# GNN kernel: exact-thirds biases, split sums in layer 1, and a re-ordered layer 0

## The diff under test

- A bias is split into three bf16 parts whose sum is the fp32 value. The parts lie in partitions 0, 32 and 64 of a table `brow` (128 partitions, zero elsewhere), and a bias product is one bf16 product of a table of ones `onesb` (128 by 128) with 128 or 256 columns of `brow`. Layer 0's two biases are added up ahead. The preparation makes the table from biases that are loaded to all partitions.
- In layer 1 the bias of W2 through W3 goes the same way; the indicator row becomes a full table `indr` in bf16.
- In layer 1 a group's sums are split into two fp32r halves: ScalarE writes 4097 times the sum, VectorE makes from it, in three operations, the high and the low half; `halves_to_nodes` spreads both with fp32r products. The node one-hot is declared fp32r.
- In layer 0: `NU` is 8, the sums stand one tile step later (`LAG0 = 1`), `halves_added` stands 8 steps behind `halves_kept` in place of 1, and the offsets of a block's end differ.
- In layer 2 VectorE and ScalarE wait for layer 1's last add before they begin.

```
-    NU = 4
+    NK = 4
+    NU = 8
+        onesb = sb("onesb", [P, P], BF)
+        brow = sb("brow", [P, 7 * P], BF)
...
+            e.tensor_tensor(bias[:, 0:128], bias[:, 0:128], bneigh[:, :], ALU.add).then_inc(s_third_v, 1)
+            e.wait_ge(s_third_a, 1)
+            e.tensor_tensor(brest, bias, bup[:, :], ALU.subtract).then_inc(s_third_v, 1)
+            e.wait_ge(s_third_a, 2)
+            e.wait_ge(s_clear, 1)
+            e.wait_ge(s_third_v, 2)
+            e.tensor_tensor(brow[64:65, :], brest[64:65, :], bmid[64:65, :], ALU.subtract).then_inc(s_third_v, 1)
...
+            e.wait_ge(s_b2w3, 1)
+            e.activation(bias[:, 640:896], BO[:, 0:256], ACT.Copy).then_inc(s_prep_a, 1)
+            e.wait_ge(s_prep_a, 1)
+            e.wait_ge(s_third_v, 1)
+            e.activation(bup[:, :], bias, ACT.Copy).then_inc(s_third_a, 1)
+            e.wait_ge(s_third_v, 2)
+            e.activation(bmid[:, :], brest, ACT.Copy).then_inc(s_third_a, 1)
+            e.wait_ge(s_clear, 1)
+            e.activation(brow[0:1, :], bias[0:1, :], ACT.Copy).then_inc(s_prep_a, 1)
+            e.activation(brow[32:33, :], brest[32:33, :], ACT.Copy).then_inc(s_prep_a, 1)
...
+            LAG0 = 1
-                g, i = q // GT - 1, q % GT
+                g, i = (q - LAG0) // GT - 1, (q - LAG0) % GT
...
-                GT, (8, 14, 20, 26, 32, 33, 34, 35, 36, 42, 48, 54, 60, 62), GT, 64)
+                GT + LAG0, (10, 12, 16, 22, 32, 33, 34, 43, 44, 45, 49, 54, 59, 61), GT, 64)
...
-                    e.matmul(o[:, 0:128], ones[:, :], rows[:, 0:128], start=False, stop=False)
-                    e.matmul(o[:, 0:128], ones[:, :], rows[:, 128:256], start=False, stop=True).then_inc(s_lin0, 1)
+                    e.matmul(o[:, 0:128], onesb[:, :], brow[:, 0:128], start=False, stop=True).then_inc(s_lin0, 1)
...
-                    if q - 1 in KEEPS0:
-                        halves_added(e, d0, KEEPS0[q - 1])
+                    if q - 8 in KEEPS0:
+                        halves_added(e, d0, KEEPS0[q - 8])
...
-                        q = e.matmul(om, b2w3[:, c], indr[:, :], start=False, stop=True)
+                        q = e.matmul(om, brow[:, 640 + m * P:640 + (m + 1) * P], indr[:, :], start=False, stop=True)
...
+            def sums_scaled(e, s):
+                e.wait_ge(s_sum1, END[s] + 1)
+                if s >= 2:
+                    e.wait_ge(s_kept1, 3 * s - 4)
+                e.activation(over1[0:SL, s % 2, :], SUM[s % 2][0:SL, 0:384], ACT.Copy, bias=0.0, scale=SPLIT).then_inc(
+                    s_scaled1, 1)
+            def sums_kept(e, s):
+                o, u, hi, lo = SUM[s % 2][0:SL, 0:384], over1[0:SL, s % 2, :], held1[0:SL, s % NK, 0, :], held1[0:SL, s % NK, 1, :]
+                e.wait_ge(s_scaled1, s + 1)
+                e.tensor_tensor(u, u, o, ALU.subtract).then_inc(s_kept1, 1)
+                e.wait_ge(s_kept1, 3 * s + 1)
+                if s >= NK:
+                    e.wait_ge(s_add1, B1[s - NK] + 1)
+                e.scalar_tensor_tensor(out=hi, in0=o, scalar=SPLIT, in1=u, op0=ALU.mult, op1=ALU.subtract).then_inc(s_kept1, 1)
+                e.wait_ge(s_kept1, 3 * s + 2)
+                e.tensor_tensor(lo, o, hi.bitcast(F32), ALU.subtract).then_inc(s_kept1, 1)
+            def halves_to_nodes(e, b):
+                e.wait_ge(s_node1, SHI[b] + 1)
+                e.wait_ge(s_kept1, 3 * (SHI[b] + 1))
+                if b:
+                    e.wait_ge(s_mean1, 2 * b)
+                for s in range(SLO[b], SHI[b] + 1):
+                    c = (b - B0[s]) * P
+                    for h in range(2):
+                        m = e.matmul(acc1(b, 384), oh2[0:SL, s % ND, c:c + P], held1[0:SL, s % NK, h, :],
+                                     start=s == SLO[b] and h == 0, stop=s == SHI[b] and h == 1)
+                m.then_inc(s_add1, 1)
...
+                    if q - 1 in KEEPS1:
+                        sums_kept(e, KEEPS1[q - 1])
...
-                        keep(e, KEEPS1[q], 384, s_sum1, s_add1, s_kept1, B1[max(0, KEEPS1[q] - ND)] + 1)
+                        sums_scaled(e, KEEPS1[q])
...
-                        add_nodes(e, b, 384, 0, s_node1, s_kept1, 1, s_mean1, 2, s_add1)
+                        halves_to_nodes(e, b)
...
-                    e.matmul(o[:, 0:128], ones[:, :], rows[:, 640:768], start=False, stop=True).then_inc(s_lin2, 1)
+                    e.matmul(o[:, 0:128], onesb[:, :], brow[:, 512:640], start=False, stop=True).then_inc(s_lin2, 1)
```

More of the change, by code:

```diff
@@ L226, in build @@
         s_xhi, s_xlo = (sem(f"s_x{n}") for n in ("hi", "lo"))
+        s_clear, s_third_v, s_third_a, s_b2w3 = (sem(f"s_{n}") for n in ("clear", "third_v", "third_a", "b2w3"))
         s_prep_v, s_prep_t, s_prep_a = (sem(f"s_prep_{n}") for n in "vta")
@@ L248, in build @@
         hflat = hs[:, :, :].rearrange("p a b -> p (a b)")
+        bias, brest = (hflat[:, 3 * NT + i * 7 * P:3 * NT + (i + 1) * 7 * P] for i in range(2))
         d_cur, d_nxt, d_head = (hflat[:, i * NT:(i + 1) * NT].bitcast(I32) for i in range(3))
@@ L397, in prep_tensor @@
             e.wait_ge(s_w, W_ALL)
+            e.matmul(BO[:, 0:256], cols[:, 0:1].broadcast_to([P, P]), w3[:, 1, :], start=True, stop=False)
+            e.matmul(BO[:, 0:256], cols[:, 1:2].broadcast_to([P, P]), w3[:, 2, :], start=False, stop=True).then_inc(s_b2w3, 1)
             for m in range(2):
@@ L408, in prep_tensor @@
                 e.matmul(bank[4][:, m:m + 1], w3c[:, m * P:(m + 1) * P], u0[:, :], start=True, stop=False)
-                e.matmul(bank[4][:, m:m + 1], rows[0:1, 768 + m * P:768 + (m + 1) * P], ones[0:1, 0:1], start=False,
+                e.matmul(bank[4][:, m:m + 1], b3r[0:1, m * P:(m + 1) * P], onec[0:1, 0:1], start=False,
                          stop=True).then_inc(s_prep_t, 1)
@@ L554, in add_nodes @@
                     c = (b - B0[s]) * P
-                    m = e.matmul(acc1(b, w), oh2[0:SL, s % ND, c:c + P], held[0:SL, s % ND, c0:c0 + w], start=s == SLO[b],
+                    m = e.matmul(acc1(b, w), oh2f[0:SL, s % ND, c:c + P], held[0:SL, s % ND, c0:c0 + w], start=s == SLO[b],
                                  stop=s == SHI[b])
@@ L741, in tensor_post0 @@
                     e.matmul(o[:, 0:256], xT[:, 0, :], w1x[:, :], start=True, stop=False)
-                    e.matmul(o[:, 0:256], ones[:, :], rows[:, 256:512], start=False, stop=True).then_inc(s_p0, 1)
+                    e.matmul(o[:, 0:256], onesb[:, :], brow[:, 128:384], start=False, stop=True).then_inc(s_p0, 1)
             def pool0(e):
@@ L901, in tensor_post1 @@
                     e.matmul(o[:, 0:128], hT[:, 1, :], w4[:, 1, :], start=False, stop=False)
-                    e.matmul(o[:, 0:128], ones[:, :], rows[:, 512:640], start=False, stop=True).then_inc(s_lin1, 1)
+                    e.matmul(o[:, 0:128], onesb[:, :], brow[:, 384:512], start=False, stop=True).then_inc(s_lin1, 1)
                 elif k == 11:
@@ L1730, in any_order @@
             on(V).memset(row[:, 128:129], 1.0).then_inc(s_tick, 16)
-            blocks(8, 37, block0)
+            blocks(8, 36, block0)
             blocks(11, 39, block1)
```

74 lines of the change are left out of this document (36 added, 38 removed).

## What the kernel has to compute

```
x = layernorm(x + L0(x))   # x @ Wself.T + bself + mean_in(x[src]) @ Wneigh.T + bneigh
x = layernorm(x + L1(x))   # h = relu([x[src], e] @ W1 + b1) @ W2 + b2;  agg = mean_in(h)
                           # relu([x, agg, u] @ W3 + b3) @ W4 + b4
x = layernorm(x + L2(x))   # sums over in-edges of [x, e @ We + be][src], plus self; relu(. @ W1 + b1) @ W2 + b2
x = layernorm(x + L3(x))   # graph attention with 4 heads, softmax over in-edges, layernorm, relu
```

## The kernel as it stood

| | us |
|---|---|
| median of three runs | 6639.68 |
| profiled execution, its own time | 6636.24 |
| its span, first to last instruction | 6634.6 |
| TensorE matmuls busy (modelled ends) | 5003.7 |
| GpSimd busy | 3128.5 |
| VectorE busy | 2693.4 |
| ScalarE busy | 2014.0 |
| mean granted clock of TensorE, share of full speed | 0.854 |

### One profiled run, no edit

The page is one execution under the profiler, slowest core; times in us unless marked ns, Lnnn a source line. Parts: engine busy times, 40 slices in busy tenths (PEclk is TensorE's granted clock), DMA queues, the critical chain, the costliest instruction groups (busy, mean ns, idle before and its releaser), DMA issues.

```text
span 6634.6 us, 77138 instructions
## 1 busy us (share of the span) xinstructions
PE 5003.7 (75%) x25981; PEld 3972.7 (60%) x25981; DVE 2693.4 (41%) x10045; ACT 2014.0 (30%) x4094; POOL 3128.5 (47%) x3344
## 2 busy tenths in 40 slices
PE   6999997899999999999998999335445544554455
PEld 5888886566666666666667999334444444444444
DVE  8888885222222222222224444123333333333335
ACT  5777774122222222222223555101111111111112
POOL 1000002666666666666660000566666666666663
PEclk9999998999999999999999999666666666666667
DMA  6666665565655565656654777222222222222221
GB/s 146 145 146 145 141 145 144 172 180 176 182 176 179 178 180 178 181 175 181 178 179 148 234 234 235 75 45 48 47 49 48 49 48 48 49 48 48 48 47 26
DMA packets 479273, 842.75 MB, mean 127 GB/s; under 512 B 73876, under 2 KB 301764, under 8 KB 467364
## 3 DMA queue, kind: packets, MB, share of 16 engines
q0 software_dynamic: 141920, 462.69, 28.6%
q1 hardware_dynamic: 322852, 365.35, 18.2%
q10 hardware_dynamic: 14112, 9.74, 0.5%
HBM read 682.31 MB, written 155.18 MB: 126 GB/s over the span
## 4 chain that ended last, share of the span: by engine, by line
PE 53%; another core or an unknown queue 21%; DVE 12%; issue 11%; ACT 3%; POOL 0%; DMA 0%; ACTq 0%; DVEq 0%
PE bank L970 13%; PE bank L957 10%; PE bank L1136 8%; PE bank L657 6%; PE bank L641 3%; PE bank L555 3%; DVE ring L1345 2%; PE bank L1454 2%; DVE ring L926 1%; PE bank L1418 1%; ACT at L621 1%; DVE hs L603 1%; PE bank L1447 1%; PE bank L896 1%
## 5 line engine op out<-in xcount | busy, mean ns | idle before, releaser
L509 POOL DMA_INDIRECT ring<-ptab,src x1612 | 1525.8, 947 | 868.4 <-issue 444.1
L509 POOL DMA_INDIRECT ring<-htab,src x1612 | 1526.5, 947 | 833.9 <-issue 455.8
L970 PE MATMUL bank<-ring,oh 128*126 128x384 f32 x3224 | 1259.8, 502 | 19.5 <-issue 18.9
L926 DVE TENSOR_TENSOR ring<-bank,ring 128x512 f32<-128x512 f32 x806 | 543.7, 687 | 1733.4 <-PE bank L957 754.2
L957 PE MATMUL bank<-w1e,ea 128*128 128x256 f32 x3224 | 870.7, 393 | 180.6 <-DVE ring L926 110.0
L1454 PE MATMUL bank<-ring,oh 128*126 128x132 f32 x3224 | 683.7, 355 | 357.2 <-DVE ring L1345 193.7
L957 PEld LDWEIGHTS bank<-w1e,ea 128*128 128x128 f32 x3224 | 624.0, 196 | 490.4 <-issue 225.1
L1454 PEld LDWEIGHTS bank<-ring,oh 128*126 128x126 f32 x3224 | 578.5, 249 | 452.1 <-DVE ring L1345 241.7
L657 PE MATMUL bank<-xhl,at 128*126 128x258 f32 x4410 | 831.6, 325 | 4.0 <-ACT at L621 0.2
L621 ACT ACTIVATE at<-bank 128x343 fp32r<-128x343 f32 x1612 | 753.9, 488 | 255.3 <-PE bank L641 218.6
L940 ACT ACTIVATE ring<-ring 128x1024 f32<-128x1024 f32 x403 | 425.4, 1056 | 1328.3 <-DVE ring L926 905.0
(11 more groups left out here) (257 smaller groups left out, 4923.5 us busy)
## 6 DMA issues: line engine op xcount, KB each, us to landing
atab<-at POOLq DMA_DIRECT2D x90, 1543.5 KB, 9.6
ring<-ea_r SPq DMA_DIRECT2D x403, 256.0 KB
ea<-ea_t SPq DMA_DIRECT2D x403, 256.0 KB
adjb<-atab SPq DMA_DIRECT2D x180, 535.5 KB, 4.6
adjb<-atab SPq DMA_DIRECT2D x90, 472.5 KB, 4.1
ring<-ptab,src POOLq DMA_INDIRECT x1612
ring<-htab,src POOLq DMA_INDIRECT x1612
ptab<-pO ACTq DMA_DIRECT2D x49, 128.0 KB, 3.8
```

Of the source, the lines that this page charges most:

```text
L509: return e.indirect_dma_start(o, None, table, bass.IndirectOffsetOnAxis(ap=src[:, t:t + 1], axis=0))
L926: e.tensor_tensor(group1(gi, m % 2), MLP[m % 3][:, :].rearrange("p (g f) -> p g f", g=2), group1(gi, m % 2), ALU.add).then_inc(s_edge, 1)
L970: e.matmul(SUM[s % 2][0:SL, 0:384], slots_of(s, i), rv1[:, t // G % NR1, t % G, :], start=i == 0, stop=t == END[s]).then_inc(s_sum1, 1)
```

## Forecast, written ahead of the run

Bounds: TensorE, VectorE and ScalarE coupled in layer 0, gathers in layer 1, TensorE in layer 2. Terms -85 - 2 - 10 - 19 + 3 = -113 us gave 6523 to 6525 us; own range 6490 to 6570, 8 in 10 from 6445 to 6605.

## On the chip

The edit saved 2.5% of the run time.

The changed kernel takes 6471.8 us (median; 6469.3 to 6474.4) against 6635.9 us before (6630.7 to 6645.4): a ratio of 0.9752, 95% interval 0.9741 to 0.9762, some 164 us less.

| stretch, us | before | after | difference | predicted |
|---|---|---|---|---|
| preparation, to the first one-hot | 48.4 | 54.1 | +5.7 | +3 |
| layer 0, first to last one-hot | 1028.7 | 895.2 | -133.5 | -85 |
| layer 0's drain, to the first gather | 41.8 | 30.8 | -11.0 | -2 |
| layer 1, first to last gather | 2370.6 | 2369.2 | -1.4 | -7 |
| layer 1's end, to the first sum of layer 2 | 58.9 | 52.7 | -6.2 | -3 |

A forecast was written before the change was run, and what follows sets the result against it.

The forecast's parts named there:

- The sum: Whole kernel: layers 0, 1 and 2, drain and preparation together save 113 us, giving 6523 to 6525 us.
- the first rival: Layer 1 loosens too: half to all of TensorE's freed 109 us shortens GpSimd's stops, 6426 to 6480 us; chance 0.14.
- What bounds what: Layer 0: TensorE, VectorE and ScalarE near their limit, coupled by small buffers; layer 1: gathers, TensorE second; layer 2: TensorE.
- Biases, layer 0: Layer 0's block ends: two full-depth bf16 products replace three one-row ones, 1.23 us per block, 60 us (44 to 70).
- Layer 0's order: Layer 0: eight one-hot buffers, later sums and joined halves, other offsets remove 35 of TensorE's roughly 50 us of waits.
- The store: Layer 0: ScalarE's wait for a group's adjacency store to land comes next at 10.4 us per group; 10 us given back.
- a sign of being wrong: Layer 0 or the gathers: ScalarE waits for the store, or gathers take longer than 1.5 us each.
- Drain: Layer 0's drain: five of the short products stand there, 2 us saved.
- Layer 1: Layer 1: gathers set the pace; TensorE freed of 109 us, but only 7 us saved, and 3 at the end.
- the third rival: Layer 1: VectorE's three operations per group delay the gather loop, 150 us, 6685 us; half shown 6610; chance 0.11.
- Layer 2: Layer 2: one cheaper bias product per block, with TensorE the bound, saves 19 us (15 to 22).
- Preparation: Preparation: VectorE and ScalarE pass 896 columns to and fro in some eight steps, 3 us more (0 to 8).

## Looking back

### Why the prediction was right or wrong

- **The sum**: 113 us less predicted, 164 measured. 6471.8 us lies in the range of 8 in 10 (6445 to 6605), but 18 us under the forecast's own, 6490 to 6570, and among the times of the first rival (6426 to 6480), whose mechanism did not occur. Layer 0 alone makes 48.5 us of the difference.
- **What bounds what** held: TensorE with its small rings in layer 0, not TensorE and not VectorE in layer 1, TensorE in layer 2. That it is the gathers in layers 1 and 3 fits their unchanged pace; what holds them at it is open.
- **Biases, layer 0**: 60 us predicted, 59.9 measured alone; that it agrees so well is luck. The new products are cheaper than taken (0.05 and 0.11, not 0.11 and 0.12), and not all 49 block ends lie in the stage: three of the 128-column products and four of the 256-column ones stand in the drain. With the prices of the rows (0.74 - 0.05 = 0.69 and 0.72 - 0.11 = 0.61) the sum is 46 x 0.69 + 45 x 0.61 = 59 us.
- **Layer 0's order** is the term that was mis-sized: 35 us of waits predicted, 70 to 77 measured. I took about 50 us as the sum of TensorE's waits, because the rows for matmul and weight load overlap in part; from start to start they were 82 us, 49 for one-hots and 27 for copies. And I let a rest stand for the ring that in truth went with the offsets and the joined halves, which I had priced at nothing. The reason given for the gain, eight buffers as a cushion, is not enough: alone they brought 5 us of layer 0, and taking them out of the changed kernel cost 26.
- **The store** gave back 10 us in the sum and nothing in the run: ScalarE waited 26 us, in pieces of 2.5 us at most, and TensorE hardly noticed (2.3 us), at 9.95 us per group (895.2 / 90) and not 10.4. The prediction had named this wait as a sign of being wrong; it came, and cost nothing.
- **Drain**: 2 us predicted, for five short products; ten one-row products stand there (six of 128 columns, four of 256), seven of them at the lower clock. They make about 6 us; the rest of the 11 us is one hold in the profile of before.
- **Layer 1** is unchanged, as predicted; TensorE was freed of a little more than the 109 us predicted: 50 us by the sums, as predicted (173 pairs of 0.35 us for products of 0.65), and some 68 by the biases (3 x 49 x 0.46, with 0.05 for the new product), and none of it shows in the gathers. The busy row fell by 54 us only (0.906 to 0.884 of 2360), not 100; its ends are modelled. In the third rival a sum was off: VectorE's 150 us would have eaten the 106 us of the other stages at 0.7 of their price, not 0.8.
- **Layer 2**: 23.6 us, not 19, again because a product of full depth is cheaper than the 0.11 us I took; from its start to the next it is 0.03:

```profile
3708.33 0.39 PE L1138 MATMUL bank<-l2w,tS 128*128 128x128 f32 x2
3708.55 0.22 PE L1139 MATMUL bank<-brow,onesb 128*128 128x128 bf16 x1
3708.58 5.47 PE L1194 MATMUL bank<-yhl,adj 128*126 128x256 f32 x44
```

- **Preparation**: 5.7 us, not 3. Not the passes between VectorE and ScalarE were the larger part: the last load landed later, and TensorE began at 39.76 us where it had begun at 35.07.

```profile
39.76 1.19 PE L414 MATMUL bank<-w,cols 128*128 128x256 f32 x2 [39.76 <-DMA l3b<-L_beta]
```

### What to carry to other kernels

Size a stall by the distances between starts on the engine that sets the end, not by adding rows of waits, and say for each wait which edit takes it away. A start, too, can be recorded ahead of the end of the product before it, so compare the same stretch, from the same product ahead, in both kernels. A deeper ring lets the engine that fills it run ahead into its own later waits, so look at whatever it waits for in the same queue; here the ring of eight paid once two such steps stood seven and eight steps later, and bought next to nothing alone. Give a small product the full depth of its neighbours; a one-row bf16 product of 128 columns among them cost 0.25 us here, one of full depth 0.05.

### What the runs showed that I had not expected

- A bf16 product with one row of depth cost 0.2 us more than the same product with 128 rows, half of it at the product ahead.
- A single-pass product of 128 columns with four-byte operands took 0.105 us, a bf16 one 0.05, a four-byte one of 384 columns 0.18.
- A clearing of 4.09 us on GpSimd stretched a VectorE operation on SBUF operands from 0.35 to 4.31 us. In the prediction I had called the opposite, VectorE holding GpSimd's gathers, unlikely for layer 1's operations, and there it did not occur. The Trainium skill (SBUF — State Buffer, Who interferes with whom) says that a VectorE operation in a two-port mode and GpSimd lock each other out of a shared port, and that the one issued first holds it for its whole instruction. At layer 2's end the clearing began first, and the trace agrees (3.49 us for the VectorE operation); in layer 0's drain VectorE's record begins 0.15 us before the clearing's, and VectorE was held all the same. No row here names the mode.
- Over the fourteen profiles layer 1's gathers took 2367 to 2377 us and layer 3's 2342 to 2358, so a few us there are no effect of an edit.
